# A DLRM tower on eight cores: ten instead of seven tables looked up by one-hot products, 32 instead of 38 gathers

## The chip, the cores and the metric
One Trainium2 chip, a program on all 8 cores. Each core works on an eighth of the batch. The time is device microseconds of the slowest core; lower is better.

## What is computed
A batch of 2048 samples has 26 table lookups of 128 features each and one dense row of 128. All 27 vectors of a sample are multiplied with each other; the 351 products above the diagonal and the dense row go through three layers.

```python
e = jnp.stack([tbl_0[ids[:, 0]], tbl_1[ids[:, 1]],
...
               tbl_25[ids[:, 25]]], axis=1)
all_emb = jnp.concatenate([bottom_output[:, None, :], embeddings], axis=1)
gram = jnp.einsum('bfd,bgd->bfg', all_emb, all_emb)
return gram[:, _TRIU_I, _TRIU_J]
...
h = jnp.concatenate([z, r_bottom_output], axis=1)
h = jnp.maximum(h @ W_top1 + b_top1, 0.0)
h = jnp.maximum(h @ W_top2 + b_top2, 0.0)
y = h @ W_top3
```
The sizes that matter: tables 6, 7, 8, 9, 10, 12, 16, 21, 22, 25 have 1000 rows each, the others 1250 to 125,000. Everything is float32.

## The kernel before
A core has B = 256 samples in TILES = 2 tiles of 128. All vectors end in the tile XT, features in the partitions, 32 places per sample (27 used, the rest zero). There are two ways in.

**Gathers (POOL).** 19 tables are read row by row with indirect DMAs: a gather fetches 128 rows, one per partition, into `rows`. GROUPS lists them: for each tile three gathers that fetch the three features beyond the first 16 (L63) from tables of their own ("alone"), 128 samples each, then groups of four gathers that fetch 16 features of 32 samples from one joined table (L69); the last block is cut into 16, 8 and 8 samples. That makes 12 groups, 38 gathers. After each gather POOL writes a pause tile `spare` (L299). The alone gathers use the raw index tile, the joined ones `row_index`, which DVE makes by adding each table's start (L482). PE transposes a group into PSUM ("rows", L356), ScalarE copies it to XT (L623).

**One-hot products (PE).** Seven small tables (ONEHOT) lie in SBUF as a whole, eight rows per partition. In order:
- "spread" (L307): PE spreads a table's ids over the partitions, less 8 times the partition; ScalarE copies two tables' ids at once (SETS) to `ids_rel` (L588).
- "one-hot" (L493): DVE compares them with k = 0 to 7, eight compares per set, except two that ScalarE makes (L598, L600). A set of two tables has 512 columns, the last set, with one, 256.
- "split": for all tables but the first ScalarE makes the high part of the table (L614) and DVE the low part (L499), in a ring of four.
- "read" (L337): PE multiplies, eight products for the first table, 16 for the others (high and low part); ScalarE copies a set's result to XT (L619).

**Grams and layers.** "gram" v multiplies 16 samples (the last two: 8) with themselves in two PSUM banks in turn (L379); DVE and ScalarE take two blocks each (L508, L509, L630, L631). Grams 0 to 7 are the first tile, 8 to 16 the second. After a tile: pairs (DVE transposes, L522), packs (L534, L640), turn high and low (PE L402, L409), layer 1 (L418; its part from the dense row is "bottom", L393), layer 2 (L435), layer 3 (L444), y (L561).

**Order.** Every engine walks the one list STEPS and does its share of each step, in that order. A step that waits on one engine holds up all that is behind it on that engine. "warm" 12 are products on zeros between the spreads and the first read (L315). SP issues the loads: ids, index, tables 0 and 1, misc, the other tables, and after group 2's gathers w1 and w2.

The first gram waits for all one-hot sets and its group of rows:

```python
                if v == 0:

                    pe.wait_ge(padding_set, 1)
                    pe.wait_ge(ids_rel_made, len(SETS))
                    waits.insert(0, (onehot_moved[(len(SETS) - 1) % 2], (len(SETS) + 1) // 2))
```

Of the kernel before, what the change touches and what calls it, by code (L numbers as in the profile page):

```python
# [90 lines left out]
STEPS = [("spread", 0), ("spread", 1), ("one-hot", 0), ("split", 1), ("spread", 2), ("spread", 3), ("one-hot", 1),  # L91
         ("warm", 12), ("split", 2), ("split", 3),
         ("read", 0), ("rows", 0), ("place bottom", 0), ("one-hot", 2), ("split", 4), ("split", 5), ("read", 1), ("rows", 1),
         ("one-hot", 3), ("split", 6), ("read", 2), ("rows", 2), ("read", 3), ("rows", 3),
         ("gram", 0), ("gram", 1), ("gram", 2), ("gram", 3), ("gram", 4), ("rows", 4), ("gram", 5), ("gram", 6), ("gram", 7),
         ("rows", 5), ("bottom", 0), ("pairs", 0), ("packs", 0), ("turn high", 0), ("rows", 6), ("turn low", 0),
         ("layer 1", 0), ("gram", 8), ("rows", 7), ("gram", 9), ("bottom", 1), ("gram", 10), ("rows", 8),
         ("gram", 11), ("gram", 12), ("rows", 9), ("gram", 13),
         ("rows", 10), ("gram", 14), ("rows", 11), ("gram", 15), ("gram", 16), ("pairs", 1), ("packs", 1),
# [655 lines left out]
```

## Time and profile before

| | us |
|---|---|
| median of 3 runs | 85.17 |
| lowest, highest | 82.62, 85.32 |
| the profiled execution | 83.22 |
| its span (slowest core, 3) | 81.6 |
| spans of the other cores | 78.6 to 79.9 |

The span runs from the first to the last instruction of a core; the time has the launch around it. Busy shares on core 3: PE 82%, POOL 70%, ACT 50%, DVE 49% of the span. A fp32 product is recorded as two instructions, one with fp32r as one. The chain of waits names, backward from the last instruction, what each step was released by.

### The profile page before, as it was taken

The page shows a single profiled execution, that of the slowest core. Times are in us where ns is not written, and L with a number is a line of the kernel's source. Part 1 is how long each engine was busy: PE and PEld are TensorE (multiplying, and loading weights), DVE is VectorE, ACT ScalarE, POOL GpSimd, SP SyncE. Part 2 cuts the span into 40 slices and gives each one's busy share as a digit, 9 for nine tenths or more (in the row PEclk, how much of TensorE's full clock was granted, in tenths as well). Part 3 has the DMA queues.
Part 4 walks back from the last instruction along what each step waited for, and adds up shares of the span by engine and source line. Part 5 has one row for each costly group of instructions (what it writes and reads, how often), then busy time and mean ns, then how long its engine had stood idle before and what let it go on. Part 6 is the DMA issues. An engine that isn't in the chain of part 4 may idle for free.

```text
span 81.6 us, 1301 instructions; the slowest of 8 cores (78.6 to 81.6 us)
## 1 busy us (share of the span) xinstructions
PE 66.9 (82%) x438; PEld 61.3 (75%) x438; DVE 39.7 (49%) x93; ACT 41.0 (50%) x84; POOL 56.8 (70%) x80
## 2 busy tenths in 40 slices
PE   2999999999999949399908977969334999799990
PEld 2977689989999938389908966959224999598980
DVE  0205999999849980045413491031133044584321
ACT  4103988800999481295454493313633547953310
POOL 5189999899999989989988998998998910000000
PEclk9999999999999999999998589999995558999999
DMA  0799999995117898212112112111111110000000
GB/s 0 152 225 221 289 323 301 289 251 175 40 32 104 233 291 261 82 32 62 34 44 64 32 32 60 36 32 54 42 40 48 48 32 0 0 0 0 0 0 1
DMA packets 2536, 8.09 MB, mean 99 GB/s; under 512 B 889, under 2 KB 1018, under 8 KB 2146
## 3 DMA queue, kind: packets, MB, share of 16 engines
q1 hardware_dynamic: 1314, 5.53, 24.5%
q0 software_dynamic: 1216, 2.49, 12.2%
q8 instruction: 3, 0.05, 0.3%
q14 instruction: 3, 0.02, 0.2%
HBM read 8.01 MB, written 0.00 MB: 98 GB/s over the span
## 4 chain that ended last, share of the span: by engine, by line
POOL 60%; PE 18%; issue 9%; DMA 5%; ACT 3%; POOLq 1%; SPq 0%; DVE 0%
POOL rows L294 41%; POOL spare L299 19%; PE ps_gram L379 7%; PE ps_rows L435 4%; DMA rows<-joined,row_index 3%; DMA index<-index_parts 2%; PE ps_rows L356 2%; PE ps_h L418 2%; PE ps_onehot L418 2%; PE ps_gram L444 1%; ACT XT L623 1%; ACT gram L631 1%; ACT gram L630 1%; POOLq L298 1%; PE ps_gram L409 1%
## 5 line engine op out<-in xcount | busy, mean ns | idle before, releaser
L294 POOL DMA_INDIRECT rows<-joined,row_index x32 | 32.2, 1007 | 5.3 <-POOL spare L299 2.8
L379 PE MATMUL ps_gram<-XT 128*128 128x104 f32 x128 | 19.5, 308 | 4.2 <-ACT XT L623 3.9
L379 PEld LDWEIGHTS ps_gram<-XT 128*128 128x128 f32 x128 | 18.2, 222 | 5.2 <-ACT XT L623 4.8
L299 POOL MEMSET spare<- 128x384 f32 x37 | 17.2, 465 | 0.0
L493 DVE TENSOR_SCALAR onehot<-ids_rel 128x512 fp32r<-128x512 f32 (+1 forms) x30 | 15.2, 575 | 3.4 <-ACT ids_rel L588 3.4
L508 DVE COPY gram<-ps_gram 32x104 f32<-32x104 f32 (+1 forms) x17 | 5.3, 314 | 23.3 <-PE ps_gram L379 16.7
L337 PE MATMUL ps_onehot<-onehot,table_hi 128*128 128x256 f32 x48 | 12.1, 292 | 1.0 <-DVE table_lo L499 1.0
L623 ACT COPY XT<-ps_rows 128x512 f32<-128x512 f32 (+3 forms) x12 | 10.6, 883 | 4.5 <-PE ps_rows L356 1.8
L337 PE MATMUL ps_onehot<-onehot,table_lo 128*128 128x256 f32 x48 | 11.6, 282 | 0.0
L356 PE MATMUL ps_rows<-misc,rows 128*128 128x128 f32 x38 | 7.3, 312 | 4.9 <-issue 2.6
L630 ACT COPY gram<-ps_gram 32x104 f32<-32x104 f32 (+1 forms) x17 | 5.4, 317 | 11.0 <-PE ps_gram L379 7.2
L337 PEld LDWEIGHTS ps_onehot<-onehot,table_hi 128*128 128x128 f32 x48 | 9.1, 190 | 1.5 <-DVE table_lo L499 1.4
L356 PEld LDWEIGHTS ps_rows<-misc,rows 128*128 128x128 f32 x38 | 5.2, 164 | 5.5 <-DMA rows<-joined,row_index 2.7
L337 PEld LDWEIGHTS ps_onehot<-onehot,table_lo 128*128 128x128 f32 x48 | 9.2, 191 | 0.0
L315 PE MATMUL ps_rows<-h 128*128 128x128 f32 x36 | 7.2, 383 | 1.5 <-DVE h L478 1.5
L315 PEld LDWEIGHTS ps_rows<-h 128*128 128x128 f32 x36 | 6.8, 290 | 2.1 <-issue 2.1
L499 DVE TENSOR_TENSOR table_lo<-table,table_hi 128x1024 fp32r<-128x1024 f32 x6 | 7.1, 1214 | 1.3 <-ACT table_hi L614 1.3
L294 POOL DMA_INDIRECT rows<-alone,index x6 | 5.8, 974 | 2.7 <-DMA index<-index_parts 1.9
L619 ACT COPY XT<-ps_onehot 128x512 f32<-128x512 f32 (+1 forms) x4 | 3.9, 972 | 7.4 <-PE ps_onehot L337 5.7
L614 ACT CAST table_hi<-table 128x1024 fp32r<-128x1024 f32 x6 | 6.2, 1060 | 0.4 <-DMA table<-small 0.3
L509 DVE COPY gram<-ps_gram 32x104 f32<-32x104 f32 (+1 forms) x17 | 5.4, 320 | 0.2
L631 ACT COPY gram<-ps_gram 32x104 f32<-32x104 f32 (+1 forms) x17 | 5.4, 320 | 0.2
(48 smaller groups left out, 69.5 us busy)
## 6 DMA issues: line engine op xcount, KB each, us to landing
table<-small SPq DMA_DIRECT2D x2, 1024.0 KB
table<-small SPq DMA_DIRECT2D x3, 512.0 KB, 4.7
w_sb<-w SPq DMA_DIRECT2D x1, 1024.0 KB, 7.8
rows<-joined,row_index POOLq DMA_INDIRECT x32, 2.6
w_sb<-w SPq DMA_DIRECT2D x1, 512.0 KB
misc<-misc_in SPq DMA_DIRECT2D x1, 200.5 KB, 7.4
rows<-alone,index POOLq DMA_INDIRECT x6
index<-index_parts SPq DMA_DIRECT2D x1, 38.0 KB, 1.9
```

Of the source, the lines that this page charges most:

```text
L294: nc.gpsimd.indirect_dma_start(rows[:, q, :], None, source, bass.IndirectOffsetOnAxis(ap=row, axis=0)).then_inc(rows_ready[n], 16)
L299: nc.gpsimd.memset(spare[:, :], 0.0).then_inc(pause_over, 1)
L315: nc.tensor.matmul(ps_rows[0][:, 0:TILE], h2[:, 0, 0, :], h2[:, 0, 0, :], start=True, stop=True)
L337: last = nc.tensor.matmul(ps_onehot[p % 2][:, i * B:(i + 1) * B], part[:, k * D:(k + 1) * D], onehot[0:VP, p % RING, k, i, :].bitcast(dt), ...
L356: last = nc.tensor.transpose(ps_rows[n % 2][:, i * 128:(i + 1) * 128], rows[:, gather + i, :], ident[:, :])
L379: last = nc.tensor.matmul(ps_gram[v % 2][:, i * S * GW:(i + 1) * S * GW], four.rearrange("p s f -> p (s f)"), four[:, :, 1:F], start=True, ...
L493: last = nc.vector.tensor_scalar(onehot[0:VP, p % RING, k, 0:size, :], ids_rel[0:VP, SETS[p][0]:SETS[p][-1] + 1, :], float(k), None, ALU.i ...
L499: nc.vector.tensor_tensor(table_lo[0:VP, slot, :], table[0:VP, n, :], table_hi[0:VP, slot, :].bitcast(fp32), ALU.subtract).wait_op(hi_made ...
L614: nc.scalar.copy(table_hi[0:VP, before % SPLIT_RING, :], table[0:VP, n, :]).wait_op(table_ready[LOAD_OF[n]], 16, GE).then_inc(hi_made, 1)
L623: nc.scalar.copy(dst, src).wait_op(rows_full[n % 2], n // 2 + 1, GE).then_inc(rows_moved[n % 2], 1)
L630: nc.scalar.copy(*blocks[0]).wait_op(gram_full, v + 1, GE)
L631: nc.scalar.copy(*blocks[1]).then_inc(gram_moved[v % 2], 1)
```

## The change
Tables 21, 22 and 25 move from the gathers to the one-hot products. ONEHOT has ten tables in five sets of two; two more table loads of 1 MB come in place of the last of 0.5 MB. GATHERED has exactly 16 tables, so the six gathers from tables of their own and their two groups are gone; all 32 gathers take 16 features of eight samples, and the first one waits for `row_index`. There is a fifth spread, one-hot, read, and splits 7 to 9; the last read stands behind the row group 3 and directly ahead of gram 0, with gram 0 to 7 now in one piece. The ids tile and its float form lie in the room of w1's tile, so w1's load waits for the spreads; the result y lies in `ids_rel`; the fifth set of ids uses the first PSUM bank again.

```diff
-ONEHOT = [6, 7, 8, 9, 10, 12, 16]
+ONEHOT = [6, 7, 8, 9, 10, 12, 16, 21, 22, 25]
...
-LOADS = [[0], [1], [2, 3], [4, 5], [6]]
+LOADS = [[0], [1], [2, 3], [4, 5], [6, 7], [8, 9]]
...
 for t in range(TILES):
-    add_group(t * TILE, TILE, JOINED, REST)
     blocks = [BLOCK] * (TILE // BLOCK)
...
-STEPS = [("spread", 0), ("spread", 1), ("one-hot", 0), ("split", 1), ("spread", 2), ("spread", 3), ("one-hot", 1),
+STEPS = [("spread", 0), ("spread", 1), ("one-hot", 0), ("split", 1), ("spread", 2), ("spread", 3), ("spread", 4), ("one-hot", 1),
...
-         ("one-hot", 3), ("split", 6), ("read", 2), ("rows", 2), ("read", 3), ("rows", 3),
-         ("gram", 0), ("gram", 1), ("gram", 2), ("gram", 3), ("gram", 4), ("rows", 4), ("gram", 5), ("gram", 6), ("gram", 7),
-         ("rows", 5), ("bottom", 0), ("pairs", 0), ("packs", 0), ("turn high", 0), ("rows", 6), ("turn low", 0),
+         ("one-hot", 3), ("split", 6), ("split", 7), ("read", 2), ("rows", 2), ("one-hot", 4), ("split", 8), ("split", 9),
+         ("read", 3), ("rows", 3), ("read", 4),
+         ("gram", 0), ("gram", 1), ("gram", 2), ("gram", 3), ("gram", 4), ("gram", 5), ("gram", 6), ("gram", 7),
+         ("rows", 4), ("bottom", 0), ("pairs", 0), ("packs", 0), ("turn high", 0), ("turn low", 0),
...
-        ids_in = sb("ids_in", [NO + 1, B + NO * 128], i32)
-        ids_f = sb("ids_f", [NO + 1, B])
...
+        y = ids_rel[0:1, 0, :]
+
+        w1_flat = w1_sb.rearrange("p c n -> p (c n)")
+        ids_in = w1_flat[0:NO + 1, 0:B + NO * 128].bitcast(i32)
+        ids_f = w1_flat[0:NO + 1, B + NO * 128:B + NO * 128 + B]
...
-        y = sb("y", [1, B])
...
-        ps_ids = ps_h1[0:2] + ps_gram
+        ps_ids = ps_h1[0:2] + ps_gram + ps_h1[0:1]
...
             sp.wait_ge(rows_ready[2], GROUPS[2][1] * 16)
+            sp.wait_ge(ids_spread, len(SETS))
...
-            pool.wait_ge(index_ready, 16)
-            for n, (gather, size, _, _, feature, _) in enumerate(GROUPS):
-                if n == 1:
-                    pool.wait_ge(index_made, 1)
+            pool.wait_ge(index_made, 1)
+            for n, (gather, size, *_) in enumerate(GROUPS):
                 for q in range(gather, gather + size):
...
+                if p == 4:
+                    pe.wait_ge(ids_rel_made, 1)
```

Two places in the order of instructions. The first is DVE from its third block of compares to the first gram copy; before:

```order
L493 TENSOR_SCALAR onehot<-ids_rel 128x512 x8
L499 TENSOR_TENSOR table_lo<-table,table_hi 128x1024 x2
L493 TENSOR_SCALAR onehot<-ids_rel 128x256 x8
L499 TENSOR_TENSOR table_lo<-table,table_hi 128x1024
L508 COPY gram<-ps_gram 32x4x26
```
and in the changed kernel, where L489 is the compare, L495 the low part and L504 the gram copy:

```order
L489 TENSOR_SCALAR onehot<-ids_rel 128x512 x8
L495 TENSOR_TENSOR table_lo<-table,table_hi 128x1024 x2
L489 TENSOR_SCALAR onehot<-ids_rel 128x512 x8
L495 TENSOR_TENSOR table_lo<-table,table_hi 128x1024 x2
L489 TENSOR_SCALAR onehot<-ids_rel 128x512 x8
L495 TENSOR_TENSOR table_lo<-table,table_hi 128x1024 x2
L504 COPY gram<-ps_gram 32x4x26
```
The fourth block is twice as wide, a fifth block and three more low parts stand ahead of the first gram copy.

The second place is PE from the end of the last one-hot product to the first turn; before (L337 product, L356 transposes of a row group, L379 grams, L393 bottom, L402 turn high):

```order
L337 MATMUL ps_onehot<-onehot,table_hi 128x256
L337 MATMUL ps_onehot<-onehot,table_lo 128x256
L356 MATMUL ps_rows<-misc,rows 128x128 x4
L379 MATMUL ps_gram<-XT 128x104 x20
L356 MATMUL ps_rows<-misc,rows 128x128 x4
L379 MATMUL ps_gram<-XT 128x104 x12
L356 MATMUL ps_rows<-misc,rows 128x128 x3
L393 MATMUL ps_h_0<-misc,w_sb 128x128
L393 MATMUL ps_h_1<-misc,w_sb 128x128
L393 MATMUL ps_onehot<-misc,w_sb 128x128 x2
L402 MATMUL ps_gram<-misc,packed 125x128
```
and in the changed kernel (L333, L352, L375, L389, L398 in the same roles):

```order
L333 MATMUL ps_onehot<-onehot,table_hi 128x256
L333 MATMUL ps_onehot<-onehot,table_lo 128x256
L375 MATMUL ps_gram<-XT 128x104 x32
L352 MATMUL ps_rows<-misc,rows 128x128 x4
L389 MATMUL ps_h_0<-misc,w_sb 128x128
L389 MATMUL ps_h_1<-misc,w_sb 128x128
L389 MATMUL ps_onehot<-misc,w_sb 128x128 x2
L398 MATMUL ps_gram<-misc,packed 125x128
```
The row group that stood between the last product and gram 0 stands ahead of that product now, and the one that parted the grams of the first tile stands behind them.

## Rows read from the trace of the kernel before

**Rows 1.** The page's chain that ended last, shares of the span by line, core 3
```profile
POOL rows L294 41%; POOL spare L299 19%; PE ps_gram L379 7%; PE ps_rows L435 4%; DMA rows<-joined,row_index 3%; DMA index<-index_parts 2%; PE ps_rows L356 2%; PE ps_h L418 2%; PE ps_onehot L418 2%; PE ps_gram L444 1%; ACT XT L623 1%; ACT gram L631 1%; ACT gram L630 1%; POOLq L298 1%; PE ps_gram L409 1%
```
**Rows 2.** The page's groups: line, engine, op, count | busy us, mean ns | idle before
```profile
L294 POOL DMA_INDIRECT rows<-joined,row_index x32 | 32.2, 1007 | 5.3 <-POOL spare L299 2.8
...
L294 POOL DMA_INDIRECT rows<-alone,index x6 | 5.8, 974 | 2.7 <-DMA index<-index_parts 1.9
```
**Rows 3.** Timeline of PE, core 7: start, us, what, [idle before <-releaser]
```profile
4.30 3.78 PE L307 MATMUL ps_h<-ids_f,ids_in 8*128 8x256 f32 x8
...
10.57 5.49 PE L315 MATMUL ps_rows<-h 128*128 128x128 f32 x24
...
31.72 0.38 PE L337 MATMUL ps_onehot<-onehot,table_hi 128*128 128x256 f32 x1 [1.01 <-DVE table_lo L499]
...
34.57 5.08 PE L379 MATMUL ps_gram<-XT 128*128 128x104 f32 x40 [0.25 <-ACT XT L619]
...
54.60 0.66 PE L356 MATMUL ps_rows<-misc,rows 128*128 128x128 f32 x4 [1.71 <-DMA rows<-joined,row_index]
...
56.88 1.04 PE L379 MATMUL ps_gram<-XT 128*128 128x104 f32 x8
60.88 1.11 PE L356 MATMUL ps_rows<-misc,rows 128*128 128x128 f32 x4 [2.97 <-DMA rows<-joined,row_index]
61.79 3.09 PE L379 MATMUL ps_gram<-XT 128*128 128x104 f32 x16
...
74.50 2.00 PE L435 MATMUL ps_rows<-h,w_sb 128*128 128x128 f32 x16
```
**Rows 4.** Timeline of POOL, core 7: gathers 1, 16 and 38
```profile
4.30 1.09 POOL L294 DMA_INDIRECT rows<-alone,index  x1 [1.85 <-DMA index<-index_parts]
...
30.35 1.01 POOL L294 DMA_INDIRECT rows<-joined,row_index  x1 [0.16 <-POOL spare L299]
...
64.47 0.95 POOL L294 DMA_INDIRECT rows<-joined,row_index  x1 [0.17 <-issue]
```
**Rows 5.** Timeline of DVE, core 7
```profile
3.53 0.20 DVE L482 TENSOR_TENSOR row_index<-index 128x38 int32<-128x38 int32 x1
...
17.87 4.26 DVE L493 TENSOR_SCALAR onehot<-ids_rel 128x512 fp32r<-128x512 f32 x8
24.89 2.36 DVE L499 TENSOR_TENSOR table_lo<-table,table_hi 128x1024 fp32r<-128x1024 f32 x2 [2.76 <-ACT table_hi L614]
27.17 3.37 DVE L493 TENSOR_SCALAR onehot<-ids_rel 128x256 fp32r<-128x256 f32 x8
30.45 1.21 DVE L499 TENSOR_TENSOR table_lo<-table,table_hi 128x1024 fp32r<-128x1024 f32 x1
```
**Rows 6.** The chain in order of time, core 3: start, us, what
```profile
1.51 1.92 DMA index<-index_parts
```
**Rows 7.** Timeline of ScalarE (ACT), core 7
```profile
26.74 1.18 ACT L623 COPY XT<-ps_rows 128x512 f32<-128x512 f32 x1
27.70 1.07 ACT L614 CAST table_hi<-table 128x1024 fp32r<-128x1024 f32 x1
...
33.93 0.59 ACT L619 COPY XT<-ps_onehot 128x256 f32<-128x256 f32 x1 [1.65 <-PE ps_onehot L337]
...
43.90 0.34 ACT L631 COPY gram<-ps_gram 32x104 f32<-32x104 f32 x1
...
69.54 0.24 ACT L631 COPY gram<-ps_gram 32x52 f32<-32x52 f32 x1
```
**Rows 8.** The cores: span and mean granted clock
```profile
core 3: 81.6 us, clock 0.937
...
core 7: 79.3 us, clock 0.978
```
**Rows 9.** Windows, core 7: stretch, us, PE PEld DVE ACT POOL busy, clock, DMA share, GB/s
```profile
61.00:64.50 3.50, 3.50 (x19) 3.50 (x19) 0.66 (x2) 1.69 (x3) 3.00 (x6) 0.54 0.15 37
```
**Rows 10.** The page's 40 slices of 2.04 us: GB/s that DMA moved, core 3
```profile
GB/s 0 152 225 221 289 323 301 289 251 175 40 32 104 233 291 261 82 32 62 34 44 64 32 32 60 36 32 54 42 40 48 48 32 0 0 0 0 0 0 1
```

More of the change, by code:

```diff
@@ L53 @@
 JOINED = 16
-REST = len(GATHERED) - JOINED
 GROUPS = []
@@ L88 @@
 GW = F - 1
[L91 removed]
+STEPS = [("spread", 0), ("spread", 1), ("one-hot", 0), ("split", 1), ("spread", 2), ("spread", 3), ("spread", 4), ("one-hot", 1),
          ("warm", 12), ("split", 2), ("split", 3),
          ("read", 0), ("rows", 0), ("place bottom", 0), ("one-hot", 2), ("split", 4), ("split", 5), ("read", 1), ("rows", 1),
[L94 to L99 removed]
+         ("one-hot", 3), ("split", 6), ("split", 7), ("read", 2), ("rows", 2), ("one-hot", 4), ("split", 8), ("split", 9),
+         ("read", 3), ("rows", 3), ("read", 4),
+         ("gram", 0), ("gram", 1), ("gram", 2), ("gram", 3), ("gram", 4), ("gram", 5), ("gram", 6), ("gram", 7),
+         ("rows", 4), ("bottom", 0), ("pairs", 0), ("packs", 0), ("turn high", 0), ("turn low", 0),
+         ("layer 1", 0), ("gram", 8), ("rows", 5), ("gram", 9), ("bottom", 1), ("gram", 10), ("rows", 6),
+         ("gram", 11), ("gram", 12), ("rows", 7), ("gram", 13),
+         ("rows", 8), ("gram", 14), ("rows", 9), ("gram", 15), ("gram", 16), ("pairs", 1), ("packs", 1),
          ("layer 2", 0), ("turn high", 1), ("turn low", 1), ("relu 2", 0), ("layer 1", 1), ("layer 2", 1),
@@ L126, in build @@
     joined = dram("joined", (sum(SIZES[t] for t in GATHERED[:JOINED]), D))
-    alone = [dram(f"alone{n}", (SIZES[t], D)) for n, t in enumerate(GATHERED[JOINED:])]
     small = [dram(f"small{i}", (VP, len(load) * VK * D)) for i, load in enumerate(LOADS)]
@@ L276, in _ @@
             sp.wait_ge(y_made, TILES)
-            sp.dma_start(out, y[:, :]).then_inc(out_done, 16)
+            sp.dma_start(out, y).then_inc(out_done, 16)
             sp.wait_ge(out_done, 16)
@@ L283, in _ @@
             nc.gpsimd.memset(XT[:, :, F:], 0.0).then_inc(padding_set, 1)
-            pool.wait_ge(index_ready, 16)
-            for n, (gather, size, _, _, feature, _) in enumerate(GROUPS):
-                if n == 1:
-                    pool.wait_ge(index_made, 1)
+            pool.wait_ge(index_made, 1)
+            for n, (gather, size, *_) in enumerate(GROUPS):
                 for q in range(gather, gather + size):
-                    if feature == JOINED:
-                        source, row = alone[q - gather], index[:, 0, q:q + 1]
-                    else:
-                        source, row = joined, row_index[:, q:q + 1]
-                    nc.gpsimd.indirect_dma_start(rows[:, q, :], None, source,
-                                                 bass.IndirectOffsetOnAxis(ap=row, axis=0)).then_inc(rows_ready[n], 16)
+                    nc.gpsimd.indirect_dma_start(rows[:, q, :], None, joined, bass.IndirectOffsetOnAxis(
+                        ap=row_index[:, q:q + 1], axis=0)).then_inc(rows_ready[n], 16)
                     if q < NG - 1:
@@ L712 @@
     joined = np.concatenate([np.asarray(inputs[f"tbl_{t}"]) for t in GATHERED[:JOINED]], axis=0)
-    starts = np.array([sum(SIZES[t] for t in GATHERED[:f]) if f < JOINED else 0 for f in range(len(GATHERED))]).astype(np.float32).view(np.int32)
+    starts = np.array([sum(SIZES[t] for t in GATHERED[:f]) for f in range(len(GATHERED))]).astype(np.float32).view(np.int32)
     ids = np.asarray(inputs["ids"]).reshape(CORES, TILES, S, J, TABLES).transpose(0, 1, 3, 2, 4).reshape(CORES, B, TABLES)
@@ L737 @@
         "joined": joined,
-        **{f"alone{n}": np.asarray(inputs[f"tbl_{t}"]) for n, t in enumerate(GATHERED[JOINED:])},
         **{f"small{i}": np.concatenate([padded(np.asarray(inputs[f"tbl_{ONEHOT[n]}"])) for n in load], axis=1)
```

## The prediction
> **What bounds the kernel now.** I read the chain of waits first. It puts 41% of the span on L294 and 19% on L299, both POOL: the gathers and the pauses between them [rows 1]. The groups of instructions give the counts: 32 gathers from the joined table and 6 from tables of their own [rows 2]. The other engines wait for these gathers: on core 7 the transposes at 60.88 us come after 2.97 us of PE idle time that a gather's landing ended [rows 3]. So the kernel looks like one serial stream of 38 gathers with slack elsewhere.
>
> How much slack there is decides this change. I take core 7 for that, because its one-hot phase is among the latest and its trace names nearly every releaser; the slowest core, 3, comes in at the end. Its POOL timeline has two paces [rows 4]. From gather 1 (4.30) to gather 16 (30.35), while DVE is busy, 15 intervals take 26.05 us, 1.74 each; from there to gather 38 (64.47), 22 intervals take 34.12, 1.55 each. The DVE timeline shows the one-hot phase [rows 5]: eight compares of 512 columns from 17.87 to 22.13 (4.26), two low parts from 24.89 to the next row at 27.17 (2.28), eight compares of 256 columns to 30.45 (3.28), one low part of 1.21. DVE's one long gap, 2.76 us, is ended by ScalarE's high part, which stands behind the reading of product 0. After 31.66 DVE has nothing until the grams, which start at 34.57 [rows 3]. DVE has thus less than 3 us to spare before the grams, and the change puts work exactly there.
>
> **What goes.** Six gathers. The last starts after 31 intervals, not 37. Its first now waits for row_index instead of the index tile: on core 3's chain the index tile has landed at 1.51 + 1.92 = 3.43 [rows 6] and gather 1 starts 0.87 later, at 4.30; row_index is made at 3.53 + 0.20 = 3.73 [rows 5]. So 0.3 us, and 0.1 for a longer ids load ahead of it: 0.4, with bounds 0 (the 0.87 hides it) and 0.8. DVE will be busy to about 42 (below), so 21.5 intervals at 1.74 and 9.5 at 1.55: the last gather starts at 4.7 + 37.4 + 14.7 = 56.8 instead of 64.5, 7.7 us earlier. If gathers alone set the end, this would be the gain.
>
> **What comes, up to the first gram, core 7.**
> 1. Three more id spreads on PE ahead of the warm-up. Seven take 4.30 to 10.57, 0.90 each [rows 3], so 2.7 us more. Twelve warm-up products follow, whose 24 records take 5.49 us, 0.23 each, where a gram's eight records take 1.04 later, 0.13 each [rows 3]. The extra work pushes warm-up products past the moment at which PE gets fast, so about half of it comes back: +1.35 us. Bounds: 0 and 2.7.
> 2. ScalarE reads rows 0 at 512 instead of 384 columns ahead of the high part on which DVE waits: 512 take 0.96 (26.74 to 27.70 [rows 7]), so 128 more are +0.25.
> So DVE's fourth low part starts at 24.89 + 1.35 + 0.25 = 26.5. DVE's earlier work, pushed by the fifth id copy, ends before that: eight compares end at 22.1 plus at most 2.5.
> 3. From there DVE is serial: low parts 4 and 5 (2.28), one-hot 3 now at full width (4.26), low parts 6 and 7 (2.28), one-hot 4, new (4.26), low part 8 (1.21): 14.3 us, to 40.8. The order shows no other DVE work between. ScalarE's high parts 6 to 9 are 2 us in pairs and fall behind product reads that end some 3 us before DVE wants them, so they hide; with that cover gone each us is a us.
> 4. PE starts product 4 when low part 8 is there, as it does now at 31.72, 0.06 after the low part ended. Sixteen products take to ScalarE's read at 33.93, 2.21 us [rows 3, 7], of which 0.3 are the last one's way out; 16 more take 1.9. The read starts at 40.8 + 4.1 = 44.9, and at 512 columns takes 1.1 or less, so gram 0 starts at 46.0 instead of 34.6 (it starts 0.64 behind the read of 0.59 now). That is 11.4 us later, and it is the price.
>
> **From the first gram to the end.** The grams no longer wait for gathers: groups 4 to 9 land between about 40 and 59 (a gather has landed some 2.6 us after its start: the 34th starts at 64.47 - 4 x 1.55 = 58.27, its transposes at 60.88), at least 9 us ahead of their use below. So pace is that of PE, DVE and ScalarE.
> - Grams 0 to 7: now 34.57 to 44.24 (43.90 + 0.34) with one row group in between, whose reading by ScalarE (0.96 to 1.1) moves behind gram 7. Without it I take 8.7: 54.7.
> - First tile's pairs, turns and layer 1: the second tile does the same without a gather wait from 69.78 (69.54 + 0.24) to 74.50, 4.72 [rows 3, 7]; ScalarE's row copy now stands ahead of the packs, +0.3: 59.7.
> - Grams 8 to 16: four transposes, gram 9 and bottom 1 take 54.60 to 56.88, 2.3 [rows 3]; grams 8 and 10 add 1.04 less the overlap of 0.17 each: 4.0. From group 6's transposes to the last gram copy: now 60.88 to 69.78 = 8.9, less the 1.5 us that a half clock costs there (below), 7.4; some of the half clock's loss may have been hidden behind ScalarE's copies, so I take 7.8, between 7.4 and 8.9: 71.5.
> - Tail: 69.78 to the span's end at 79.3 is 9.5: **81.0 us**.
> Core 7 thus goes from 79.3 to 81.0. The gain of 7.7 on POOL is covered completely by a stretch that was hidden before.
>
> **The slowest core.** The metric is the slowest of eight, 81.6 (core 3); core 7 has 79.3 [rows 8]. What makes a core late is the half clock: on core 7 the granted clock is 0.54 from 61.0 to 64.5, behind the 2.97 us of idle time at 60.88 [rows 9]; four transposes take 1.11 instead of 0.66 and two grams 3.09 instead of twice 1.04 [rows 3], 1.5 us in all. In the new kernel PE is idle about 2.3 us before product 3's first low part and again before product 4, and then works densely. I allow one such stretch on the slowest core: 82.5. The profiled execution took 83.22 for a span of 81.6, 1.6 more: **84.1 us**, 1.1% above it. The median of the three runs shown is 85.17, 2.3% above the profiled one, and the fastest 82.62; I state the time on the scale of the profiled execution and keep the upper runs inside the range.
> The Trainium skill ("TensorE: Matmul & The Clock Gate", section "HAM oscillation — how this bites in real kernels") says that bursts of matmuls parted by long waits for data each begin at the slow clock. By that rule both bursts (product 4 and the grams behind it, and product 3) start slow, and the slower rival below is the one to expect; core 7's rows agree for a 3 us wait, and no row of core 7 has the 2.3 us one.
>
> **Edits that I price at nothing.** The tables 21, 22, 25 add 1.5 MB to 8.1 MB: at 290 GB/s, 5 us behind loads that end near 20, where the rate falls [rows 10], and the new ones are wanted from 28 us on. The weights are issued after 12 gathers instead of 11, near 27; they are wanted at 54 and have 27 us to land. The ids tile (11 rows of 6 KB for 8 rows of 4.6 KB) shares w1's room: its load may take 0.1 us longer, and the wait for the spreads is long over when w1 is issued. y in ids_rel: nothing waits.
>
> **Rivals.**
> - *Slower: the half clock comes more than once on the path.* For it: the two PE waits above, and that behind them no gather wait is left to hide a slow PE. Against: other cores pass waits of 1 us unharmed. From the second stretch on it decides: 81.0 + 3.0 + 1.6 = 85.6, with a third 87.1, 3 to 5% slower.
> - *Faster: the one-hot stretch is shorter than summed.* For it: cores differ; the clock rises before the spreads on some, and every one of my steps at its lower bound (1.35 to 0, 0.25 to 0, POOL's 0.4) takes 2 us off. Then 79.0 + 1.6 = 80.6. At the limit, gathers still set the end: 79.3 - 7.7 + 1.6 = 73.2; against that stands DVE's sum, 8.7 us more work where 3 are free.
> - *No change on any account*: no stretch of half clock at all, 82.6, inside the forecast's own range.
>
> **How the numbers follow.** Forecast 0.50 (own range 82.4 to 85.2), slower rival 0.33, faster rival 0.17. A measurement of this kernel tells about 2% from no change, 1.7 us. From the slower rival 0.33 and a tail of the forecast 0.02 make slower 0.35; of the faster rival 0.15 is beyond 2%; same is 0.50. The range leaves out the gather-bound limit and what lies beyond a third slow stretch: 80.8 to 87.5.
>
> **What would show it.** POOL's last gather near 57; DVE without a gap of a us from 26.5 to 42, with two blocks of eight wide compares; the first gram near 46; PE never waiting for a gather after it; the last gram copy near 71.5 on core 7. The forecast is wrong if the first gram starts before 43, if a gather's landing still ends PE waits after it, or if the granted clock is 0.5 in product 4 and again in the grams.

## The result, and the profile after

The changed kernel takes 87.38 us (median of four runs, 86.81 to 88.12), the kernel before beside it 84.00 (82.62 to 85.32). The ratio is 1.053, 95% interval 1.044 to 1.062: slower by 5%. Some executions of any kernel on 8 cores fall into a slower state, so the ratio sets only the faster ones against each other: 87.66, 86.81 and 87.11 against 82.62 and 82.82. The profiled execution took 87.66 us, its slowest core 86.0. The page's chain that ended last, core 3, first by engine, then by line:

```profile
PE 49%; DVE 16%; ACT 16%; issue 14%; another core or an unknown queue 1%; DVEq 0%
PE ps_gram L375 17%; DVE onehot L489 9%; DVE table_lo L495 6%; PE ps_h L303 6%; ACT XT L619 5%; PE ps_rows L431 4%; PE ps_gram L303 4%; PE ps_onehot L333 4%; PE ps_rows L311 3%; PE ps_h L414 3%; PE ps_onehot L414 3%; ACT XT L615 2%; ACT gra
```

POOL had 60% of the chain before [rows 1] and is gone from it. In its place stand PE's products and VectorE's compares (L489) and low parts (L495): the bound has moved. Timelines of core 3 (start us, us, what, idle before it and what ended it): DVE, then PE, then the last gather on POOL.

```profile
19.81 4.26 DVE L489 TENSOR_SCALAR onehot<-ids_rel 128x512 fp32r<-128x512 f32 x8
27.72 2.36 DVE L495 TENSOR_TENSOR table_lo<-table,table_hi 128x1024 fp32r<-128x1024 f32 x2 [3.65 <-issue]
29.99 4.27 DVE L489 TENSOR_SCALAR onehot<-ids_rel 128x512 fp32r<-128x512 f32 x8
34.18 2.35 DVE L495 TENSOR_TENSOR table_lo<-table,table_hi 128x1024 fp32r<-128x1024 f32 x2
36.45 4.59 DVE L489 TENSOR_SCALAR onehot<-ids_rel 128x512 fp32r<-128x512 f32 x8
40.96 2.34 DVE L495 TENSOR_TENSOR table_lo<-table,table_hi 128x1024 fp32r<-128x1024 f32 x2
```
```profile
13.13 5.49 PE L311 MATMUL ps_rows<-h 128*128 128x128 f32 x24
18.41 3.79 PE L333 MATMUL ps_onehot<-onehot,table 128*128 128x256 f32 x15
...
47.42 5.07 PE L375 MATMUL ps_gram<-XT 128*128 128x104 f32 x40 [1.11 <-ACT XT L615]
52.79 1.14 PE L375 MATMUL ps_gram<-XT 128*128 128x104 f32 x8 [0.30 <-issue]
54.43 1.11 PE L375 MATMUL ps_gram<-XT 128*128 128x104 f32 x8 [0.50 <-ACT gram L627]
55.88 1.14 PE L375 MATMUL ps_gram<-XT 128*128 128x104 f32 x8 [0.34 <-ACT gram L627]
...
64.50 1.04 PE L375 MATMUL ps_gram<-XT 128*128 128x104 f32 x8
```
```profile
57.53 0.95 POOL L288 DMA_INDIRECT rows<-joined,row_index  x1 [0.17 <-issue]
```

From 27.72 to 43.30 VectorE has no gap: this is the serial stretch that covers the gain on the gathers. Gram 0 starts at 47.42, and no PE wait behind it is ended by a gather; the last gather starts at 57.53.

The eight cores are not alike, and the slowest differs from the rest in one place. The cores, and core 4's PE timeline at the grams:

```profile
core 0: 83.2 us, clock 0.979
...
core 2: 81.1 us, clock 1.000
core 3: 86.0 us, clock 0.980
core 4: 82.3 us, clock 0.979
...
core 7: 78.6 us, clock 0.935
```
```profile
47.31 7.94 PE L375 MATMUL ps_gram<-XT 128*128 128x104 f32 x64 [1.10 <-ACT XT L615]
```

Core 4 reaches gram 0 only 0.11 us earlier than core 3 and runs its first eight grams (64 matmuls) without a break. Core 3 is held up: PE's rows have a gap from gram 5 on, the copies come late from gram 3 on. VectorE's first copy of a gram waits for the gram, so it shows when the gram was finished; POOL's timeline shows what stands beside it (both core 3; grams 2 to 5):

```profile
50.56 0.33 DVE L504 COPY gram<-ps_gram 32x104 f32<-32x104 f32 x1 [0.40 <-PE ps_gram L375]
...
52.08 0.32 DVE L504 COPY gram<-ps_gram 32x104 f32<-32x104 f32 x1 [0.85 <-PE ps_gram L375]
...
53.62 0.32 DVE L504 COPY gram<-ps_gram 32x104 f32<-32x104 f32 x1 [0.89 <-PE ps_gram L375]
...
55.17 0.32 DVE L504 COPY gram<-ps_gram 32x104 f32<-32x104 f32 x1 [0.89 <-PE ps_gram L375]
```
```profile
51.34 0.95 POOL L288 DMA_INDIRECT rows<-joined,row_index  x1 [0.17 <-issue]
...
52.88 0.95 POOL L288 DMA_INDIRECT rows<-joined,row_index  x1 [0.17 <-issue]
...
54.43 0.95 POOL L288 DMA_INDIRECT rows<-joined,row_index  x1 [0.17 <-issue]
```

The copies are 1.54 us apart (core 4's eight grams take 7.94, 0.99 each), the last three each 0.74 behind the start of a gather: in this stretch core 3 finishes one gram per gather. The next copy comes 2.3 us later, at 57.45, so that pace isn't kept up. Windows of core 3, the same columns as [rows 9], tell where its clock was low:

```profile
36.26:39.67 3.41, 3.41 (x18) 3.41 (x17) 3.41 (x7) 0.64 (x1) 3.25 (x4) 0.50 0.07 19
40.00:47.00 7.00, 5.57 (x45) 5.12 (x43) 3.30 (x4) 2.68 (x3) 6.34 (x9) 1.00 0.14 39
47.00:51.00 4.00, 3.58 (x30) 3.48 (x31) 1.73 (x6) 2.12 (x7) 3.67 (x6) 1.00 0.12 37
51.00:59.70 8.70, 6.21 (x48) 5.42 (x47) 3.47 (x11) 3.51 (x12) 6.65 (x10) 1.00 0.15 45
```

The granted clock was 0.50 (1.2 GHz) only from 36.3 to 39.7, while VectorE worked without a gap: product 3 was slow there, and the low parts ended 15.6 us behind low part 4, as on core 2, whose clock is 1.000 throughout. Core 4 had the same slow product 3. In the slow grams the granted clock is 1.00 (2.4 GHz).

Core 0 lost time at another place. Its PE timeline and a window of it:

```profile
41.52 0.58 PE L333 MATMUL ps_onehot<-onehot,table_hi 128*128 128x256 f32 x1 [1.92 <-DVE table_lo L495]
```
```profile
42.00:45.00 3.00, 3.00 (x16) 3.00 (x16) 0.60 (x1) 0.00 (x0) 2.83 (x4) 0.51 0.10 27
```

Behind that wait product 4 ran at 0.51 from 42 to 45 us. On this core gram 0 comes 5.6 us after the last low part ends (42.60 to 48.21) instead of 4.1 on the others. That is 1.5 us, on the path, and core 0 is the second slowest with 83.2.

The kernel before has the same slow stretch on its core 3 (DVE timeline; gram copies 1.5 and 2.3 us apart):

```profile
39.03 0.33 DVE L508 COPY gram<-ps_gram 32x104 f32<-32x104 f32 x1 [0.57 <-PE ps_gram L379]
...
40.56 0.32 DVE L508 COPY gram<-ps_gram 32x104 f32<-32x104 f32 x1 [0.86 <-PE ps_gram L379]
...
42.87 0.32 DVE L508 COPY gram<-ps_gram 32x104 f32<-32x104 f32 x1 [1.64 <-remote]
```

There gram 0 to copy 7 takes 12.8 us against 9.6 to 9.8 on most others. The waits for gathers that follow absorb all of these 3 us: gram 8 starts at 53.0, and at 51.9 to 54.7 on the other cores. In the second tile the core is late once more. Gram 10 and the copy that waits for it, then the transposes of the next group, and the clock (PE, DVE, PE, window, all core 3):

```profile
58.74 1.14 PE L379 MATMUL ps_gram<-XT 128*128 128x104 f32 x8 [1.43 <-ACT XT L623]
...
62.34 0.33 DVE L508 COPY gram<-ps_gram 32x104 f32<-32x104 f32 x1 [2.42 <-remote]
...
62.45 1.11 PE L356 MATMUL ps_rows<-misc,rows 128*128 128x128 f32 x4 [2.56 <-issue]
```
```profile
61.30:68.10 6.80, 5.65 (x27) 5.66 (x28) 1.96 (x6) 3.45 (x8) 3.77 (x6) 0.50 0.14 39
```

The copy starts 3.6 us behind its gram, and 1.1 on the other cores; the transposes start 1.6 us later than on core 7 [rows 3], and the half clock lasts 6.8 us, about twice as long as on most other cores. Both lie ahead of the 2 us by which this core ends last [rows 8]; how they share them isn't shown. In the changed kernel nothing waits for gathers behind gram 0, and the loss of the first tile reaches the end.

### The profile page after: what moved, and what is told of

The parts are those of the page before. It is cut to its first block, busy times and chain, and to the rows that moved or that the text cites. A ratio compares the mean times of both kernels' runs of the same rounds, so it can differ in the third digit from the quotient of the medians.

```text
span 86.0 us, 1398 instructions; the slowest of 8 cores (78.6 to 86.0 us)
## 1 busy us (share of the span) xinstructions
PE 73.7 (86%) x486; PEld 67.2 (78%) x486; DVE 48.8 (57%) x104; ACT 44.1 (51%) x87; POOL 50.2 (58%) x68
## 4 chain that ended last, share of the span: by engine, by line
PE 49%; DVE 16%; ACT 16%; issue 14%; another core or an unknown queue 1%; DVEq 0%
PE ps_gram L375 17%; DVE onehot L489 9%; DVE table_lo L495 6%; PE ps_h L303 6%; ACT XT L619 5%; PE ps_rows L431 4%; PE ps_gram L303 4%; PE ps_onehot L333 4%; PE ps_rows L311 3%; PE ps_h L414 3%; PE ps_onehot L414 3%; ACT XT L615 2%; ACT gram L627 2%; ACT gram L626 2%; ACT onehot L596 2%
## 5 line engine op out<-in xcount | busy, mean ns | idle before, releaser
L489 DVE TENSOR_SCALAR onehot<-ids_rel 128x512 fp32r<-128x512 f32 x38 | 21.1, 623 | 3.2 <-issue 3.2
L333 PE MATMUL ps_onehot<-onehot,table_hi 128*128 128x256 f32 x72 | 19.4, 306 | 2.7 <-DVE table_lo L495 2.7
L375 PE MATMUL ps_gram<-XT 128*128 128x104 f32 x128 | 17.3, 279 | 3.4 <-ACT XT L619 1.2
L375 PEld LDWEIGHTS ps_gram<-XT 128*128 128x128 f32 x128 | 15.4, 191 | 5.0 <-ACT XT L619 1.7
L333 PE MATMUL ps_onehot<-onehot,table_lo 128*128 128x256 f32 x72 | 18.9, 298 | 0.0
L333 PEld LDWEIGHTS ps_onehot<-onehot,table_hi 128*128 128x128 f32 x72 | 14.9, 206 | 3.4 <-DVE table_lo L495 3.3
L293 POOL MEMSET spare<- 128x384 f32 x31 | 15.6, 503 | 0.0
L504 DVE COPY gram<-ps_gram 32x104 f32<-32x104 f32 (+1 forms) x17 | 5.3, 312 | 17.1 <-PE ps_gram L375 15.9
L333 PEld LDWEIGHTS ps_onehot<-onehot,table_lo 128*128 128x128 f32 x72 | 14.9, 207 | 0.0
L495 DVE TENSOR_TENSOR table_lo<-table,table_hi 128x1024 fp32r<-128x1024 f32 x9 | 10.6, 1215 | 5.1 <-issue 3.6
L615 ACT COPY XT<-ps_onehot 128x512 f32<-128x512 f32 x5 | 5.4, 1070 | 13.9 <-issue 13.6
L610 ACT CAST table_hi<-table 128x1024 fp32r<-128x1024 f32 x9 | 9.1, 1059 | 1.0 <-DMA table<-small 1.0
L619 ACT COPY XT<-ps_rows 128x512 f32<-128x512 f32 (+2 forms) x10 | 9.2, 918 | 0.1
L303 PE MATMUL ps_h<-w_sb 11*128 11x256 f32 x12 | 5.7, 643 | 0.0
L352 PE MATMUL ps_rows<-misc,rows 128*128 128x128 f32 x32 | 5.1, 272 | 0.0
```

Source lines behind the costliest of these rows:

```text
L293: nc.gpsimd.memset(spare[:, :], 0.0).then_inc(pause_over, 1)
L303: last = nc.tensor.matmul(ps_ids[p][:, i * B:(i + 1) * B], spread_weights[:, n * 128:(n + 1) * 128], ids_f[:, :], start=True, stop=True)
L333: last = nc.tensor.matmul(ps_onehot[p % 2][:, i * B:(i + 1) * B], part[:, k * D:(k + 1) * D], onehot[0:VP, p % RING, k, i, :].bitcast(dt), ...
L375: last = nc.tensor.matmul(ps_gram[v % 2][:, i * S * GW:(i + 1) * S * GW], four.rearrange("p s f -> p (s f)"), four[:, :, 1:F], start=True, ...
L489: last = nc.vector.tensor_scalar(onehot[0:VP, p % RING, k, 0:size, :], ids_rel[0:VP, SETS[p][0]:SETS[p][-1] + 1, :], float(k), None, ALU.i ...
L495: nc.vector.tensor_tensor(table_lo[0:VP, slot, :], table[0:VP, n, :], table_hi[0:VP, slot, :].bitcast(fp32), ALU.subtract).wait_op(hi_made ...
```

## The experiments

e1 to e4 shared a chip, and so did e5 to e8, e9 to e12 and e13 to e16. "Copy 7" is the end of the last copy of gram 7, read from the DVE and ACT timelines of the profiled execution. In the changed kernel and its variants an undisturbed core takes 8.63 to 8.68 us from gram 0 to copy 7, then 4.82 to 5.06 to gram 8, 12.0 to the last copy and 9.5 to its end.

**e1, one-hot 3 earlier.**
```
-  ("one-hot", 2), ("split", 4), ("split", 5), ("read", 1), ("rows", 1), ("one-hot", 3), ("split", 6)
+  ("one-hot", 2), ("one-hot", 3), ("split", 4), ("split", 5), ("read", 1), ("rows", 1), ("split", 6)
```


> The changed kernel with one edit: the compares of set 3 stand ahead of splits 4 and 5 in the list, so DVE does them in its gap of 2.2 to 3.65 us while it waits for the high part of table 4. Theory A (DVE's serial stretch sets the first gram): gram 0 starts 2.3 to 3.6 us earlier on every core (core 3 near 44, the others 43 to 44), the last gram copy moves as much, slowest span 82.5 to 83.7. Theory B (another engine or the gathers set it): gram 0 stays near 47 and the span at 86. Theory C on core 3 (its grams 3 to 7 are slow whenever they run): core 3 still ends about 3.6 us behind cores with the same gram 0.

Five runs, 84.21 to 88.67, median 87.0. Gram 0 came at 43.5 to 45.3, some 2 us earlier than in the changed kernel, and six cores ended at 78.8 to 80.3 in the profiled run. The cores whose product 0 was early (14.9 us) gained nothing. And core 7 took 11.08 us from gram 0 to copy 7 and 5.56 to gram 8, core 5 10.19 and 6.51. The one-hot order does set gram 0 on most cores; the total is set by the slow core.

**e2, all pauses longer.** `PAUSE = 384` becomes 608.

> The changed kernel with a pause tile of 608 instead of 384 columns after each gather: each gather comes some 0.23 us later than the one before, so the last starts about 7 us later, near 64.5. Theory A (gathers are off the path): first gram unchanged, slowest span 86 within 0.5; at most the early core 7 gains 1 us or so of length at its end, since it reads its last row group at 66.5. Theory B (gathers still set the end): span 90 or more.

86.18 and 86.74 us. The last gather started at 63.2 to 64.3, 6 us later, yet every stretch behind gram 0 kept its length: the gathers are off the path. Gram 0 was expected unchanged and came at 45.2 to 49.7, 1 to 2 us later on most cores: VectorE's blocks of eight compares took longer beside the longer pauses (4.98 to 5.77 us on core 7 instead of 4.3 to 4.6), for which no run shows the reason. And no core was slow in the grams (8.6 to 8.7 us on all), which I had not asked for and which led to e6.

**e3, warm-up first.**
```
-  ("split", 1), ("spread", 2), ("spread", 3), ("spread", 4), ("one-hot", 1), ("warm", 12), ("split", 2)
+  ("split", 1), ("one-hot", 1), ("warm", 12), ("spread", 2), ("spread", 3), ("spread", 4), ("split", 2)
```


> The changed kernel with the 12 warm-up products behind the second id spread instead of behind the fifth (and set 1's compares ahead of them in the list). Theory D (PE gets fast only behind full-size products, id spreads with 11 rows don't bring it there): the clock rises during or right behind the warm-ups, the last six spreads take 0.45 us each instead of 0.9, product 0 starts near 16 instead of 18.4, gram 0 up to 2 us earlier unless the later id copies hold ScalarE up. Theory E (any activity counts): PE is no faster in the spreads, product 0 stays near 18.4. Slowest span 84 to 85 for D, 86 for E.

88.32 us. The six later spreads took 3.08 us behind the warm-up (13.43 to 16.51, core 4) instead of 5.25 (7.88 to 13.13), product 0 started at 15.1 to 16.5 on most cores. But it then took 5.4 us on six of them instead of 3.6 to 4.0, so that of some 2 us saved on PE about half a us reached low part 4 (median 26.6 instead of 27.05). Gram 0 came at 43.9 to 47.0. Core 7 took 11.55 and 7.18 us for the two stretches, so the total is no better.

**e4, table 6 direct.** `DIRECT = [0]` becomes `[0, 6]`: the table is read in full precision, without high and low part.

> The changed kernel with table 6 of the ten multiplied directly in fp32 (8 products of 0.45 us) instead of in high and low part (16 of 0.12): one low part (1.14 us) less on DVE, one high part less on ScalarE, 1.7 us more on PE while it would wait for DVE. Theory A (DVE sets the first gram): gram 0 about 1.1 us earlier, slowest span near 84.9, although PE does more. Theory B (PE sets it): gram 0 up to 1.7 us later, span 87 to 88.

85.37 us. Gram 0 at 44.6 to 44.7 on the cores whose product 0 was late, where the changed kernel has 46 to 48, with more work on PE and one low part less on VectorE. So PE doesn't set gram 0. ScalarE has one high part less too, but e1, which moved VectorE's compares alone, speaks for VectorE, and so does its timeline without a gap. Cores 7 and 5 were slow again (11.82 and 9.53 to copy 7).

**e5, the changed kernel again**, on another chip.

> The changed kernel unedited, on the chip of the other experiments. Theory A (one core of a chip retires gram matmuls late, whatever the kernel does there): the cores without it reach gram 0 at 46 to 48 us and end near 82, one core takes over 11 us instead of 8.64 from gram 0 to the end of copy 7 and over 5.5 instead of 4.84 for the next stretch, and ends at 85 to 87; total 86.5 to 88.5. Theory B (what made the slow core of the first profile was an accident of that run): all cores end by 83.5, total 85.

86.02 and 87.84 us. Core 3 took 10.73 and 8.08 us for the two stretches and ended at 84.4, with gram 0 at 43.9, as early as cores 2 and 4 (43.8, 43.6), which are not slow, and 2 us ahead of the other five: it isn't slow because it is late. Theory A, with 10.73 where I had asked for over 11; core 1 was a little slow too (9.14 and 5.49).

**e6, late gathers spread out.**
```
+LATE_PAUSE = 608
+LATE_FROM = 24
-  nc.gpsimd.memset(spare[:, :], 0.0).then_inc(pause_over, 1)
+  nc.gpsimd.memset(spare[:, 0:(LATE_PAUSE if q >= LATE_FROM else PAUSE)], 0.0).then_inc(pause_over, 1)
```


> Pause between gathers 608 instead of 384 columns from gather 24 on only (near 45 us), so the one-hot phase is as in the changed kernel and only the gathers beside the grams are spread out. Both theories of the path: gathers are off it, last gather near 59 instead of 57.5, gram 0 unchanged at 46 to 48, spans of undisturbed cores unchanged (82). Theory G (the slow core's late grams come from dense gathers beside them): no core is slow in grams 3 to 7, total 84.5 or less. Theory H (they don't): one core still takes 11 us or more from gram 0 to copy 7, total 86.5 to 88.5.

84.81 and 84.21 us. All cores at 8.64 to 8.68 us to copy 7, core 3 among them. Gathers 24 to 31 come every 1.73 us instead of 1.55.

**e7, four edits against VectorE's stretch.** e3's order, e1's order, `DIRECT = [0, 6]`, and `BY_SCALAR` with (3, 6), (3, 7), (4, 6), (4, 7) added.

> Four edits at once that all take from or shift VectorE's serial stretch: warm-up ahead of the later spreads, one-hot 3 right behind one-hot 2, table 6 direct (no high and low part), compares 6 and 7 of sets 3 and 4 on ScalarE. Theory V (VectorE's serial stretch sets gram 0): its work from the third set on falls from 20.8 to 16.6 us and starts at 18 instead of 27.7 less what stood ahead, so the last low part ends at 35 to 37 instead of 43.3 and gram 0 starts at 39 to 41 instead of 46 to 48; undisturbed cores end at 75 to 77, total 81 to 83 with the slow core, below the kernel before. Rival P (PE's product chain or ScalarE's queue sets gram 0): it comes at 44 or later and undisturbed cores end at 79 or later.

87.28 and 87.88 us; gram 0 at 46.2 to 49.6. Wrong, and the rival P right. Core 3 was the slow one, with 10.76 us to copy 7. DVE timeline of core 4:

```profile
18.44 7.71 DVE L489 TENSOR_SCALAR onehot<-ids_rel 128x512 fp32r<-128x512 f32 x14
27.32 2.36 DVE L495 TENSOR_TENSOR table_lo<-table,table_hi 128x1024 fp32r<-128x1024 f32 x2 [1.17 <-ACT table_hi L610]
31.02 1.23 DVE L495 TENSOR_TENSOR table_lo<-table,table_hi 128x1024 fp32r<-128x1024 f32 x1 [1.34 <-ACT table_hi L610]
32.17 3.52 DVE L489 TENSOR_SCALAR onehot<-ids_rel 128x512 fp32r<-128x512 f32 x6
39.81 2.36 DVE L495 TENSOR_TENSOR table_lo<-table,table_hi 128x1024 fp32r<-128x1024 f32 x2 [4.13 <-ACT table_hi L610]
```

VectorE now waits three times for ScalarE's high parts, 6.6 us in all. The high parts stand behind ScalarE's reads of products, and these behind products whose own low parts one-hot 3 has pushed back. Which of the four edits costs how much isn't shown.

**e8, no second warm-up.** `("warm", 12)` is taken out.

> The twelve warm-up products removed, nothing else. Theory C (the spreads alone do not raise TensorE's clock): product 0 starts about 2 us earlier than 18.4 but its 16 matmuls take 5 to 7 us instead of 4.0 at the half clock, low part 4 and gram 0 within 1 us of the changed kernel (46 to 48). Theory D (warm-ups are pure cost here): product 0 starts near 16 and takes 4.0, gram 0 at 44.5 to 46. If the slow core's lateness depends on how much PE has worked before the grams, it is less than 1.5 us here; if not, still 3 us or more.

85.14 us. Product 0 started at 13.13 on four cores and at 10.6 to 10.8 on the others, instead of 17.3 to 18.2 and 14.9 to 15.1 in e5, and took 5.93 us instead of 3.62 (core 0). Gram 0 came at 42.2 to 44.2 on seven cores (core 1 46.13): the median of the early cores is 1.1 us earlier than in e5, that of the late ones 2.2. Four cores ended at 77.4 to 78.8. Half of theory C holds (a slow product 0), the sum is theory D's: the warm-ups cost more than they give back. Core 3 was slow all the same, 10.35 and 8.77 us, with fewer matmuls ahead of its grams.

**e9, e6 and e8 together.**

> Late pause 608 from gather 24 on and no twelve warm-up products, nothing else. If the two effects are separate (warm-ups cost 2 us ahead of gram 0; dense gathers beside the grams make one core slow): gram 0 at 42 to 44.5 on all cores, no core over 9.5 us from gram 0 to copy 7, spans 77.5 to 79.5, total 80 to 81.5, 3 to 4% below the kernel before. If the slow core comes from an early or dense PE and not from the gathers, it is back at +10 us or more and the total is 84 to 86. The rate of the late gathers (1.78 instead of 1.55 us) leaves the last one at 59 to 60, whose group is wanted near 63: no PE wait for a gather.

Four runs, 80.53 to 81.52, median 81.13. The ratio to the kernel before is given as 0.960 (0.953 to 0.968), which corresponds to 84.5 us for that kernel; its four lowest of 13 on that chip took 82.53 to 83.01, and against these e9 is 2% shorter, not 4%. Gram 0 at 41.5 to 44.0 as in e8, every core at 8.64 to 8.66 to copy 7 as in e6: each effect shows in its own stretch.

**e10, e9 with e4's and e1's edits.**

> The same with table 6 direct (no low part for it) and one-hot 3 right behind one-hot 2. VectorE's serial stretch loses 1.2 us of low part and its gap: gram 0 at 40 to 42. Theory V: undisturbed cores end 2 us earlier still, 75.5 to 77.5, total 78 to 79.5. Rival (gathers are the bound again): last gather at 59 to 60, landing at 62, now is what the last transposes wait for, and cores end at 77 to 79.

Ten runs, 84.10 to 84.64, ratio 1.020 (1.017 to 1.023), gram 0 at 44.4 to 48.1: wrong by 5 us, and not by the rival that I had named. Without the warm-ups VectorE's gap ahead of low part 4, which one-hot 3 had filled in e1, is gone (in e9 low part 4 follows the compares within 0.2 us on core 4), so one-hot 3 puts low part 4 off, from 24 to 28.8. PE timeline and windows of core 1, then its DVE timeline:

```profile
30.09 0.58 PE L335 MATMUL ps_onehot<-onehot,table_hi 128*128 128x256 f32 x1 [3.68 <-DVE table_lo L497]
```
```profile
28.00:32.00 4.00, 1.91 (x9) 1.91 (x10) 4.00 (x5) 0.81 (x1) 3.67 (x6) 0.67 1.00 355
32.00:36.00 4.00, 4.00 (x20) 4.00 (x20) 4.00 (x8) 0.00 (x0) 3.54 (x5) 0.50 0.35 78
```
```profile
39.73 2.36 DVE L497 TENSOR_TENSOR table_lo<-table,table_hi 128x1024 fp32r<-128x1024 f32 x2 [3.25 <-ACT table_hi L612]
```

PE idles 3.68 us, the granted clock falls to 0.50, and product 2, behind whose reading the last high parts stand on ScalarE, runs at 1.2 GHz until 36. VectorE then waits 3.25 us for these high parts.

**e11, late gathers denser.** e6 with `LATE_PAUSE = 256`.

> The changed kernel with a pause of 256 instead of 384 columns from gather 24 on: gathers beside the grams come denser, every 1.4 us or less, the last starts near 56. Theory G (dense gathers beside the grams slow a core's grams): the slow core is slower still or a second core joins, +12 us or more from gram 0 to copy 7, total 87.5 or more. Theory H (no relation to the gathers' pace): as the changed kernel, one core at +10 to +12, total 86 to 88.

89.20 us, one execution. Gathers every 1.44 us; cores 5, 6, 7 took 14.33, 10.85 and 13.08 us to copy 7, core 4 9.75: more cores, and slower than in any run with the pause unchanged, though that was not run on this chip. Their gram copies are some 1.5 us apart here as well (core 7: 49.82, 51.35, 52.87), so they are not strictly one per gather.

**e12, the kernel before without the second warm-up.**

> The kernel before without the twelve warm-up products. There gathers set the end, so the one-hot phase comes some 2 us earlier (gram 0 near 32.5) and the total stays within 0.7 us of the kernel before. If the total falls by over 1 us, the one-hot phase was on the path before the change too and my reading of before was wrong.

83.39 and 83.25 us. Gram 0 at 32.5 to 34.6. The last gather still started at 64.1 to 65.1 and the cores ended at 78.5 to 81.8, as in [rows 8]. The ratio is given as 0.985 (0.979 to 0.990), a gain that would speak against my reading of the kernel before; but it corresponds to 84.6 us for that kernel, whose four lowest runs on this chip took 82.53 to 83.01. Against these e12 is no faster, so the expectation holds as far as two runs tell: the gathers go on setting the end. e9 is 2.2 us below e12, so its gain isn't one that the kernel before could have had from the same warm-up edit. Later gathers spread out were not tried on the kernel before.

**e13, e9 with table 6 direct**, one-hot 3 where it was.

> e9 (late pause, no twelve warm-ups) with table 6 direct and the order of one-hot 3 left as it was. One low part less (1.2 us) on VectorE: low parts end at 36.5 to 38.5, gram 0 at 40.5 to 42.5, spans 75.5 to 77.5, total 79 to 80, 5 to 6% below the kernel before. Rival: the clock falls in the idle time of PE, or product 3 in full precision stands on the path: gram 0 as in e9 (41.5 to 44) or later, total 81 or more.

80.68, 79.73, 80.60, 79.96: median 80.28, ratio 0.968 (0.958 to 0.978) to a kernel before at 83.09. All cores end within 1.7 us of each other (77.4 to 79.1). Gram 0 came at 42.4 to 44.1, where 40.5 to 42.5 was expected, and the gain is 3% and not 5 to 6: the rival's gram 0 came true, its total of 81 or more did not. The shortest time of all versions; its gain over e9 isn't measured on one chip. With one-hot 3 moved as well, e10, on another chip, has gram 0 about 4 us later (medians 46.6 and 42.7) and a total 4 us longer.

**e14, e15 and e16**: the changed kernel again, e6 again, and the changed kernel without its last eight gathers, all on e13's chip. In e16 the rows of the missing gathers are filled with zeros.
```
+  if q >= 24:
+      pool.wait_ge(pause_over, q)
+      nc.gpsimd.memset(spare[:, :], 0.0).then_inc(stand_in, 1)
+      pool.wait_ge(stand_in, q - 23)
+      nc.gpsimd.memset(rows[:, q, :], 0.0).then_inc(rows_ready[n], 16)
```


> The changed kernel unedited, control on this chip. One core slow beside the gathers: at least one core with over 10.5 us from gram 0 to copy 7; total 86 to 88.

> The changed kernel with pause 608 from gather 24 on, on the same chip. Theory G (the gathers' pace beside the grams makes the slow core): every core within 9.3 us from gram 0 to copy 7, total 84 to 85, 2 to 3% below the control. Theory H: no difference from the control over 0.5 us.

> The changed kernel with its last eight gathers (24 to 31) left out: GpSimd fills their rows with zeros after a second pause memset of 384 columns, so it still works on at about the same pace, without fetching. Theory G1 (the fetching makes the slow core): no core over 9.3 us from gram 0 to copy 7, total 84 to 85. Theory G2 (GpSimd's own memsets do): one core at 10.5 us or more, total 86 to 88. Theory H (a property of that core's PE alone): as G2.

e14: four runs, 86.42 to 89.27, median 87.51; core 1 took 11.51 and 6.45 us, core 3 9.48 and 6.49. e15: 83.71 to 84.86, median 84.48, all cores at 8.63 to 8.65. That is 3.0 us or 3.5% less; against the two lower runs of e14 (86.42 and 86.97) it is 2.2 us or 2.6%, and the two sets of runs don't touch. e16: 84.75 and 83.33, all cores at 8.64 to 8.67. Core 1's DVE copies in e14, then core 3's POOL in e16:

```profile
49.97 0.33 DVE L504 COPY gram<-ps_gram 32x104 f32<-32x104 f32 x1 [0.22 <-PE ps_gram L375]
...
51.38 0.32 DVE L504 COPY gram<-ps_gram 32x104 f32<-32x104 f32 x1 [0.74 <-PE ps_gram L375]
...
52.95 0.32 DVE L504 COPY gram<-ps_gram 32x104 f32<-32x104 f32 x1 [0.90 <-PE ps_gram L375]
...
55.27 0.33 DVE L504 COPY gram<-ps_gram 32x104 f32<-32x104 f32 x1 [1.65 <-PE ps_gram L375]
```
```profile
49.09 0.42 POOL L291 MEMSET spare<- 128x384 f32 x1
49.63 0.20 POOL L293 MEMSET rows<- 128x128 f32 x1
49.77 0.42 POOL L300 MEMSET spare<- 128x384 f32 x1
```

In e16 GpSimd works on through the grams at an even denser pace (a round takes 1.22 us), but fetches nothing, and no core is slow. So it is the indirect gathers, not GpSimd's memsets and not a core's PE by itself.

All profiled executions of changed kernels taken together: with the late gathers 1.55 us apart, eight of eight have one or two cores that take over 10 us to copy 7 (the first of the changed kernel, e1, e3, e4, e5, e7, e8 and e14); with 1.73 us, none of six (e2, e6, e9, e10, e13, e15) has a core above 8.7.

## Why the prediction was wrong

It gave 84.1 us and no measurable change the largest chance; the kernel is 5% slower. The time measured, 87.38, lies just inside the range, near its upper end, but that end was set for a reason that did not occur. Step by step, on core 4 (undisturbed), core 0 (second slowest) and core 3 (slowest), us:

| | predicted | core 4 | core 0 | core 3 |
|---|---|---|---|---|
| low part 4 starts | 26.5 | 27.6 | 27.0 | 27.7 |
| gram 0 | 46.0 | 47.3 | 48.2 | 47.4 |
| copy 7 ends | 54.7 | 56.0 | 56.9 | 59.7 |
| gram 8 | 59.7 | 60.8 | 61.7 | 64.5 |
| last copy ends | 71.5 | 72.8 | 73.7 | 76.5 |
| end of span | 81.0, slowest 82.5 | 82.3 | 83.2 | 86.0 |

*Right.* The first part of the mechanism: the gathers leave the path, and VectorE's serial stretch covers their gain. From low part 4 to gram 0 19.7 us against 19.5 predicted; from gram 0 on 8.64, 4.84, 11.98 and 9.5 against 8.7, 5.0, 11.8 and 9.5; the last gather at 57.5 against 56.8. e2 and e16 show that the gathers' landing is off the path, e1, e4 and VectorE's timeline that VectorE sets gram 0. The one stretch of half clock that was allowed on the path is there as well, with its 1.5 us, but on core 0. With it alone the slowest core would have been 83.2 and the time 84.8, inside the forecast's own range.

*Wrong: "about half of it comes back"* (the three more spreads, 2.7 us, taken as 1.35). On cores 3, 4 and 6 none came back: the 24 warm-up records take 5.49 us as before [rows 3], and product 0 starts at 18.4 instead of 15.85. Low part 4 is 1.2 us late. e8 shows the other side of this step: the warm-ups behind the spreads had themselves become a cost, 1.1 to 2.2 us of gram 0, which I hadn't asked. Core 7 is the core on which the faster rival's condition held (product 0 at 14.9): it ended at 78.6, that rival's 79.0. The metric takes the slowest, and on the other cores it didn't hold.

*Wrong, and the larger part: grams 0 to 7 at 8.7 us on every core.* The step says that behind gram 0 the pace is that of PE, VectorE and ScalarE, as no gram waits for a gather any more; the slowest core then gets 1.5 us for a half clock and nothing else. So the gathers that still run beside the grams were put at nothing. On core 3 gram 0 to copy 7 took 12.25 instead of 8.64 us at a granted clock of 1.00: 3.6 us, and e16 and e15 show that they come from these gathers. Its half clock, at 36 to 40 us, cost nothing, as VectorE was the bound there. The sum closes: 81.0 + 1.2 (low part 4) + 0.2 (to gram 0) + 3.6 (grams) = 86.0. The slower rival named nearly this total (85.6 to 87.1 us), but by a half clock that comes twice or more on the path, which the windows of core 3 rule out: that the total fits is luck. The reading of the kernel before was part of it: its core 3 was the slowest [rows 8], and I put that down to the clock without laying its gram copies beside another core's. The clock has a share there, but the copies stand 1.5 to 2.3 us apart too. A core's lateness that a wait absorbs before is a cost once the wait is gone.

The Trainium skill ("TensorE: Matmul & The Clock Gate", section "HAM oscillation — how this bites in real kernels"), weighed in the prediction, holds that bursts parted by long waits start slow. e10's products behind a 3.68 us wait agree, at 0.50. In the changed kernel the trace agrees on some cores only: product 4 behind a 1.92 us wait ran at 0.51 on core 0, and on core 5 the same wait left the clock at 1.000. The grams behind a 1.1 us wait don't start slow; there the windows show 1.00.

*Open.* Why fetching holds back a core's grams, and why core 3 or 1 on one chip and 7 and 5 on another. Shown is that it needs the late gathers (e16) and that their pace decides (1.55 us: one or two cores; 1.73: none; at 1.44, in a single execution, three and a milder fourth). In e5 it did not come from the core being late, and in e8 it was there without the warm-ups.

## What to carry to other kernels

When a change takes away waits, lay the slowest core's timeline beside an ordinary one first: what its waits absorb today will be added to the time tomorrow. When a bound moves, price again what was free under the old one (warm-ups, the pace of a background stream): here two such edits turned 5% slower into 2% faster than the kernel before (e9), and with one table read directly 3% (e13). An edit that fills a gap is worth the gap of that version alone: in e1 it gained some 2 us of gram 0 on most cores, and the same edit in e10, where the gap was gone, cost 4 us against e13.
